# Moving weight loads, x loads and mixes in a fused FFN, attention, FFN kernel on 8 cores

## The edit

It moves work without changing what is computed. `w_fr` and `w_fv` of the second FFN are issued once the transposes of tile 16 have landed. The rows of tiles 8 to 17 change their buffers: tiles 10 to 16 use a fourth one, which lies over `rl32` and the last blocks of `aT`. The fourth block of an attention tile gets its statistics among the Q products and its normalisation ahead of the QK copies. Four r mixes instead of two are made a tile early, save for tiles 2 and 16. The transposes of tiles 2 and 3, and the loads behind them, go ahead of the stores of tiles 0 and 1, and tile 3 is normalised ahead of the k mixes of tile 2. The late loads of tiles 18 on go ahead of the transposes of tile 17.

```diff
+def r_ahead(p):
+    return 1 if p in (2, 2 * NT) else 2
+
+def slots_of(n):
+    if n < NT + 2 or n > 2 * NT + 1:
+        return range(6)
+    return (0, 1, 2, 6) if n <= 2 * NT else range(3)
...
+    xpD = RC[:, 10240:12288].bitcast(F32)
...
-        s = min(range(6 if n < NT + 2 or n >= 18 else 3), key=lambda i: last_q[i])
+        s = min(slots_of(n), key=lambda i: last_q[i])
...
# sync_program
-        for p in range(NPOS):
+        for n in (2, 3):
+            dma_transposes(sy, n)
+            loads_behind(sy, n)
+        stores_ffn(sy, 0)
+        stores_ffn(sy, 1)
+        for p in range(2, NPOS):
             if p == 2 * NT:
-                dma_transposes(sy, 17)
+                banks.wait(sy, ("AV", p - 1, 7))
                 for q in range(72, 4 * NPOS):
                     if late(q):
                         load_xp(sy, q)
+                dma_transposes(sy, 17)
...
+            if p == 11:
+                banks.wait(sy, ("AV", p, 7))
+                load_xp(sy, slot_of.index(6, 52))
...
# gpsimd_program
-        for p in range(NPOS):
+        pool_rstd(g, 2)
+        pool_rstd(g, 3)
+        pool_residual(g, 0)
+        pool_residual(g, 1)
+        for p in range(2, NPOS):
...
+            if p == 2 * NT - 1:
+                banks.wait(g, ("K", p, 7))
+                pool_weights(g, "w_fk", 0)
             for n in stats_tiles(p)[:1]:
                 pool_rstd(g, n)
...
-            if p == 2 * NT - 1:
-                banks.wait(g, ("K", p, 7))
-                pool_weights(g, "w_fk", 0)
-                banks.wait(g, ("Q", p, 7))
-                pool_weights(g, "w_fr", 8192)
...
-            if p in (NT - 1, 2 * NT - 1):
+            if p == NT - 1:
                 banks.wait(g, last_v(p))
-                pool_weights(g, "w_v" if p == NT - 1 else "w_fv", 24576)
+                pool_weights(g, "w_v", 24576)
+            if p == 2 * NT - 1:
+                banks.wait(g, ("Q", p, 7))
+                banks.wait(g, last_v(p))
+                xt_there(g, 2 * NT)
+                pool_weights(g, "w_fr", 8192)
+                pool_weights(g, "w_fv", 24576)
...
# act_ffn
-            if jc < 6:
-                act_mix(s, p, "r", jc + 2)
+            if jc + 2 * r_ahead(p) < 8:
+                act_mix(s, p, "r", jc + 2 * r_ahead(p))
...
-        for i in range(4):
-            if stats:
-                act_norm(s, *stats[i])
-            if i < 2 and seven(p):
-                act_esum(s, p, i)
         if mixes:
             act_mix(s, n, "r", 0)
             act_mix(s, n, "r", 1)
+        for i in range(4):
+            if i < 2 and seven(p):
+                act_esum(s, p, i)
+            if stats:
+                act_norm(s, *stats[i])
+        if mixes:
+            act_mix(s, n, "r", 2)
+            act_mix(s, n, "r", 3)
...
# act_attn
-        if stats:
-            act_norm(s, *stats[2])
+        for m, b in stats[2:]:
+            act_norm(s, m, b)
         for j in list(range(4 * ti, 4 * ti + 4)) + list(range(4 * ti)):
-            if j == 4 * ti + 3 and stats:
-                act_norm(s, *stats[3])
...
# scalar_program
+        for b in range(4):
+            act_norm(s, 3, b)
         for i in range(8):
             act_mix(s, 2, "k", i)
-        for b in range(4):
-            act_norm(s, 3, b)
...
# v_ffn
-        for i in range(8):
+        for i in range(2 * r_ahead(p) - 2, 8):
             v_mixing(v, p, "r", i)
-            if i in (2, 4) and stats and p != 2 * NT:
+            if i in (5, 6) and stats and r_ahead(p) == 2:
                 v_stats(v, *stats.pop(0))
...
+        if mixes:
+            banks.wait(v, ("R", p, 7))
+            v_mixing(v, n, "r", 0)
+            v_mixing(v, n, "r", 1)
         if seven(p):
             v_diff(v, p, 0)
             v_diff(v, p, 1)
...
# v_attn
-            if jc < 3 and stats:
+            if jc < 4 and stats:
                 v_stats(v, *stats[jc])
...
-        if stats:
-            v_stats(v, *stats[3])
...
# vector_program
-        v_stats(v, 3, 0)
-        v_stats(v, 3, 1)
+        for b in range(4):
+            v_stats(v, 3, b)
```

More of the change, by code:

```diff
@@ L217, in build_program @@
     xTb = (xT0, xT1)
-    xp = [b[:] for b in xp3] + [xpA, xpB, xpC]
+    xp = [b[:] for b in xp3] + [xpA, xpB, xpC, xpD]
     def xkT(n):
@@ L240, in build_program @@
     d_w = {n: S("d2_" + n) for n in WN}
-    d_xp = [S(f"d_xp{i}") for i in range(6)]
+    d_xp = [S(f"d_xp{i}") for i in range(7)]
     d_xr = [S(f"d_xr{i}") for i in range(NXR)]
@@ L269, in build_program @@
     slot_of, slot_use, slot_before = [], [], []
-    last_q, count = [-1] * 6, [0] * 6
+    last_q, count = [-1] * 7, [0] * 7
     for q in range(4 * NPOS):
         n = q // 4
-        s = min(range(6 if n < NT + 2 or n >= 18 else 3), key=lambda i: last_q[i])
+        s = min(slots_of(n), key=lambda i: last_q[i])
         slot_of.append(s)
@@ L534, in late @@
     def late(q):
-        return q >= 72 and 0 <= slot_before[q] < 40
+        return (q >= 72 and 0 <= slot_before[q] < 40) or (q // 4 == 13 and slot_of[q] == 6)
     def loads_behind(sy, n):
@@ L603, in sync_program @@
                 sy.wait_ge(d_w["w_v"], 16)
+                sy.wait_ge(act_ka, 8 * NT)
+                load_xp(sy, slot_of.index(6))
             for n in stats_tiles(p)[:1]:
@@ L1148, in vector_program @@
             v_mixing(v, 2, "k", i)
-        for i, (b, h) in enumerate(prod_order(0)):
+        for b, h in prod_order(0):
             v_direct(v, 0, ("V", 0, 2 * b + h), b, h)
-            if i in (1, 3):
-                v_stats(v, 3, 2 + i // 2)
         for b, h in prod_order(1):
```

## The computation

```python
def ffn(x, W_r, W_k, W_v, mu_r, mu_k):          # token mixing with the row before
    xr = mu_r * x + (1.0 - mu_r) * x_prev
    xk = mu_k * x + (1.0 - mu_k) * x_prev
    r = sigmoid(xr @ W_r.T)
    return r * (square(relu(xk @ W_k.T)) @ W_v.T)

def attn(x, ...):                               # linear attention, causal
    q, k, v = split(layer_norm(x) @ qkv_w + qkv_b)
    k = k * sigmoid(layer_norm(x) @ gate_w + gate_b)
    q, k = elu(q) + 1, elu(k) + 1
    return (tril(q @ k.T) @ v) / (sum(q * cumsum(k)) + DEN_EPS)

x = x + 0.5 * ffn(layernorm(x), ...)            # x: (16, 2048, 1024) float32
x = x + attn(layernorm(x), ...)
x = x + 0.5 * ffn(layernorm(x), ...)
```

## Where the time went without the edit

| | before |
|---|---|
| time, median of 3 runs | 1474.5 us |
| time of the profiled execution | 1475.01 us |
| its span on the slowest core (core 0) | 1473.4 us |
| spans of the eight cores | 1446.1 to 1473.4 us |
| TensorE busy | 1341.9 us (91%) |
| VectorE busy | 908.4 us (62%) |
| ScalarE busy | 712.7 us (48%) |
| mean DMA rate | 134 GB/s |
| `w_fk`, `w_fr`, `w_fv` for the second FFN, issue to landing | 19.3, 32.3, 41.3 us |
| one mix on VectorE (`RB<-xT`), on ScalarE (`RC<-xT`) | 748 ns, 713 ns |

### Profiler output for the unedited kernel

The page is one execution under the profiler, slowest core; times in us unless marked ns, Lnnn a source line. Parts: engine busy times, 40 slices in busy tenths (PEclk is TensorE's granted clock), DMA queues, the critical chain, the costliest instruction groups (busy, mean ns, idle before and its releaser), DMA issues.

```text
span 1473.4 us, 21448 instructions; the slowest of 8 cores (1446.1 to 1473.4 us)
## 1 busy us (share of the span) xinstructions
PE 1341.9 (91%) x6464; PEld 610.9 (41%) x6464; DVE 908.4 (62%) x1565; ACT 712.7 (48%) x1122; POOL 197.5 (13%) x374
## 2 busy tenths in 40 slices
PE   3999399999998999999999799999984899999996
PEld 2344134444443444444444344444432344444443
DVE  4743576777657857548157584837415877777665
ACT  5945465776433524315225152514406477667751
POOL 3103122221200100001001010100101212222000
PEclk9999699999999999999999899999996999999998
DMA  8939689767993242331321515140486466776651
GB/s 178 196 89 175 156 202 212 172 180 175 191 216 112 73 97 91 86 115 44 78 80 47 154 44 157 44 129 30 99 160 190 95 171 171 189 201 171 150 147 76
DMA packets 138545, 196.80 MB, mean 134 GB/s; under 512 B 98368, under 2 KB 98368, under 8 KB 137408
## 3 DMA queue, kind: packets, MB, share of 16 engines
q1 hardware_dynamic: 126768, 142.73, 33.9%
q0 software_dynamic: 11664, 52.70, 20.4%
HBM read 143.22 MB, written 50.33 MB: 131 GB/s over the span
## 4 chain that ended last, share of the span: by engine, by line
PE 57%; DVE 11%; DMA 9%; issue 8%; SPq 6%; ACT 6%; POOL 1%; DVEq 0%; ACTq 0%; POOLq 0%
PE ps L332 20%; PE ps L350 15%; PE ps L338 11%; SPq L557 6%; PE ps L482 5%; PE ps L466 4%; DMA RC<-x 4%; ACT RC L729 3%; DMA y1s<-RC 2%; DVE RB L895 2%; DVE RC L959 2%; ACT RC L734 2%; DVE bst L879 2%; PE ps L396 1%; DMA xp<-x 1%
## 5 line engine op out<-in xcount | busy, mean ns | idle before, releaser
L332 PE MATMUL ps<-RB,RW 128*128 128x512 bf16 x1280 | 282.1, 382 | 23.6 <-DVE RB L895 23.6
L338 PE MATMUL ps<-RW,RB 128*128 128x512 bf16 x1088 | 237.4, 379 | 14.9 <-DVE RB L895 14.8
L332 PE MATMUL ps<-xT,RW 128*128 128x512 bf16 x1152 | 249.6, 379 | 0.0
L350 PE MATMUL ps<-RW,RB 128*128 128x512 bf16 x816 | 184.7, 388 | 36.1 <-DVE RB L905 35.9
L332 PEld LDWEIGHTS ps<-RB,RW 128*128 128x128 bf16 x1280 | 126.1, 99 | 177.5 <-issue 28.8
L332 PEld LDWEIGHTS ps<-xT,RW 128*128 128x128 bf16 x1152 | 112.7, 98 | 135.9
L338 PEld LDWEIGHTS ps<-RW,RB 128*128 128x128 bf16 x1088 | 105.5, 98 | 146.5 <-issue 21.4
L786 ACT ACTIVATE RC<-ps,cder 128x512 f32<-128x512 f32 x64 | 44.0, 687 | 249.4 <-PE ps L332 249.4
L895 DVE SCALAR_TENSOR_TENSOR RB<-xT,cols_s,RC 128x512 bf16<-128x512 bf16 x128 | 93.7, 748 | 112.0 <-ACT RC L729 112.0
L635 POOL TENSOR_SCALAR vare<-mv 128x1 f32<-128x1 f32 x96 | 32.7, 340 | 835.5 <-DVE mv L881 834.9
L350 PEld LDWEIGHTS ps<-RW,RB 128*128 128x128 bf16 x816 | 80.6, 99 | 138.5 <-issue 47.0
(11 more groups left out here) (92 smaller groups left out, 1405.4 us busy)
## 6 DMA issues: line engine op xcount, KB each, us to landing
xr<-y1s SPq DMA_DIRECT2D x32, 512.0 KB, 4.9
y2s<-xr SPq DMA_DIRECT2D x32, 512.0 KB, 3.6
RC<-x POOLq DMA_DIRECT2D x28, 512.0 KB, 11.3
y1s<-RC SPq DMA_DIRECT2D x28, 512.0 KB, 8.4
xp<-y1s SPq DMA_DIRECT2D x28, 512.0 KB, 3.6
RC<-y2s POOLq DMA_DIRECT2D x28, 512.0 KB, 9.9
y<-RC SPq DMA_DIRECT2D x28, 512.0 KB, 7.0
xp<-y2s SPq DMA_DIRECT2D x23, 512.0 KB, 5.1
```

The source lines that it names most:

```text
L332: op = t.matmul(out=ps[:], lhsT=w(cc), rhs=act(cc), start=(cc == 0), stop=(cc == 7))
L338: op = t.matmul(out=ps[:], lhsT=act(cc)[:, b * 128:(b + 1) * 128], rhs=rhs(cc, h), start=(cc == 0), stop=(cc == 7))
L350: op = t.matmul(out=ps[:], lhsT=lhs(cc), rhs=w_7[:, slot, cc, :], start=(first and cc == 0), stop=(last and cc == 3), skip_group_check=True)
```

## Timing with the edit

The kernel now needs 3.8% less time.

| | before | after |
|---|---|---|
| median | 1477.55 us | 1420.21 us |
| ratio to before (95% interval) | | 0.962 (0.9563 to 0.9676) |
| span of the profiled execution, slowest core | 1473.4 us (core 0) | 1422.8 us (core 1) |
| mean span of the eight cores | 1463.2 us | 1412.3 us |
| TensorE busy, slowest core | 1341.9 us (91%) | 1342.4 us (94%) |

The median of before was taken again beside the changed kernel, hence 1477.55 us and not 1474.5 us. Some executions are disturbed for reasons outside the kernel and stand outside the ratios, so where a median includes one the ratio is used.

What follows compares the result with a forecast made beforehand. TensorE bounds the kernel, busy 1341.9 of 1473.4 us. Terms 27 + 16 + 9 + 13 - 10 give 55 us at best; 48 us less was forecast, 1426 us, range 1411 to 1446.

Steps and rivals of the forecast that it cites:

- Entry to tile 16: K's 23.6 us wait before tile 16: transposes, freed of the weight load, end near 1062 us; 27 us less.
- Tile 2: V's 24.8 us wait in tile 2: x loads go some 25 us sooner, less normalisation and late sums; 16 us less.
- The 4 us that V would still wait: At V of tile 2, sums were still to end about 4 us late.
- Tile 12: TensorE's 11.3 us idle in tile 12: an earlier fourth block removes about 9 us.
- R's wait: R's 14.8 us of waits, in 13 times, go with four mixes ahead; counted as 13 us less.
- The price: Two mixes ahead of V's first differences cost 0.5 us in each of 11 tiles; first FFN's stores may return 5 us.
- the next wait: Some of the 55 us gained at best would meet a following wait, so 48 us less was forecast.

## Afterwards

### Why the prediction was right or wrong

The change made the kernel faster, 1477.6 to 1420.2 us (ratio 0.962, 0.9563 to 0.9676), against a forecast of 1426 us. The main cause is that two stops of TensorE shrank, in attention and behind it. The entry to tile 16 and tile 16 itself took 22.9 us less in the mean of the cores (19.6 + 3.3), because the transposes of tile 16 no longer ran beside the second FFN's weights (5.4 us for four in place of 42.4 us) and, with a fourth x buffer, began earlier; and tile 12 took 12.9 us less, by that buffer and the earlier fourth block. That is 35.8 of the 50.9 us by which the mean span fell. The first FFN gave only 5.1 us net (17.2 us less in tile 2, 11.3 us more in tiles 3 to 7, 0.8 us more ahead), the second FFN's later tiles 7.5 us, tiles 8 to 11 2.5 us.

- **Entry to tile 16, forecast 27 us less.** Right in kind: 22.9 us. The wait of 23.6 us became 3.7 us, and four transposes were issued within 5.4 us where they had taken 42.4 us. The reason given, the weights in front, is shown: with the weights alone put back the transposes took 38.3 us again. What the step missed is that the fourth x buffer removes most of the same stop. It put the end of the transposes near 1062 us, from their old start; they ended at 1031.8 us. With the weights put back K waited only up to 11.5 us, and that stretch grew by 5.0 us; with the buffer taken away by 1.0 us. The two gains overlap and may not be added. The 4 us missing are mostly a matter of the core: the 23.6 us were the slowest core's, the mean was 21.9 us, and 3.7 us remain.
- **Tile 2, forecast 16 us less.** Measured 17.2 us less in the tile and 0.8 us more ahead. The 4 us that V would still wait are there (4.09 us). Putting that order back cost the tile 16.9 us.
- **Tile 12, forecast 9 us less.** Measured 12.9 us, and 12.8 us came back when the buffer was taken away. The term was mis-sized: the idle time fell as forecast, by 9.5 us on the slowest cores (11.3 to 1.8 us), but I left out that TensorE had also run at a lower clock, 0.93 in that window before and 1.00 after, which made 3.0 us of busy time (65.7 to 62.8 us).
- **R's wait, forecast 13 us less.** R's wait did go, from 14.8 to 2.0 us. In tiles 17 to 23 four early mixes took 7.4 us less than two. In tiles 3 to 7 the 5.8 us of R's waits came back as waits at V.
- **The price, forecast 5 us at V and 5 us in stores.** This is the step that failed. I put the price at V's first differences, 0.5 us in each of 11 tiles, and laid the rest on the stores being reached sooner. At V's differences there was almost none: tiles 17 to 23 gained 7.4 us of the 7.8 us of R's waits. In tiles 3 to 7 four early mixes cost 10.1 us on top of the 5.8 us that they saved at R. The price came through the engine that was not limiting. ScalarE's normalisations moved behind two mixes and a copy, so transposes and x loads moved too, up against the residual additions, which landed in 12.1 us in place of 10.8 us; in TensorE's chain at tile 4 an addition and the store behind it, which frees the buffers of the next R outputs, took 24.7 us in place of 21.5 us. With two early mixes and only ScalarE's order moved tiles 3 to 7 took 6.8 us more and the kernel 1420.6 us in place of 1411.9 us, and the waits at R and V there were 13.0 us, as long as with four early mixes (12.9 us), against 8.4 us. That the x loads are what slows the additions fits the order of issue, but was not tested by itself. The time gained at tile 2 explains 4.4 us of the loss in tiles 3 to 7 at most: with tile 2 late again, tiles 3 to 7 still took 214.1 us, against 207.2 us before.
- **What four early mixes are worth in the whole kernel** stays open. With two in their place, and VectorE's statistics of tile 2 put back, the kernel took 1411.9 us and its mean span was 7.0 us shorter. But 5.0 us of the 7.0 us are the statistics in tile 2, where the number of early mixes is the same, and the other stretches differ by 2.0 us in sum, less than the 3.5 us by which tiles 3 to 7 vary between kernels with the same code there.
- **What the forecast did not see: the gate weights.** The waits stand in tiles 3 to 6, the four tiles that each load 1 MB of them, and not in tile 7 or, but for about 1.8 us in tile 19, in tiles 17 to 23, which have the same four mixes. With those loads issued behind the R products the V waits of tiles 3 to 7 fell from 12.9 to 3.0 us, the stores there landed in 7.5 us in place of 8.4 us, and the kernel took 1408.8 us with all four mixes in place, its slowest execution (1409.7 us) below the fastest of the changed kernel (1414.0 us).
- **The 4 us at V of tiles 2 and 16**, which the forecast had for tile 2, were not run alone. In these two tiles all four blocks' statistics stand between the last r mix and the sums of the weights; with two of the blocks put back among tile 2's r mixes its V waited 1.1 us and the tile took 5.0 us less, with ScalarE's order as changed or as before, while V of tile 16, where they stayed, waited 4.1 us as in the kernel after. So these 4 us are a price of VectorE's order and not of the tile.

The total landed within 6 us of the forecast although one step failed, and that is partly luck, because errors met: 4 us less than forecast at the entry to tile 16, 4 us more at tile 12. R's 13 us, the price of 10 us and the 7 us held back for "the next wait" come to a loss of 4 us; measured were 7.5 us less in tiles 17 to 23 and 11.3 us more in tiles 3 to 7, also a loss of 4 us, with the price where the forecast had not looked.

On the DMA side the Trainium skill, "DMA: Bandwidth & Descriptors", section "Queues, rings and completion order", says that each DMA engine goes round-robin between the queue rows it has work for, packet by packet. The trace agrees as far as it goes: with GpSimd's weights in flight the four transposes on SyncE's queue took 38.3 us in place of 5.4 us, though the two queues are not the same. On the slower V, the Trainium skill, "TensorE: Matmul & The Clock Gate", section "Part 1: The HAM clock gate (the "warmup" mystery)", says that the array's clock is gated by how busy it has been, at half or full rate. The traces agree: 56 V products took 12.0 to 12.4 us after waits of up to 1.9 us and, but for two cases (12.0 us after 3.1 us, 12.25 us after 2.95 us), 13.5 to 15.2 us after waits of 2.8 us or more; tiles 3 and 4 of the slowest core, with waits of 5.2 and 5.6 us, had a granted clock of 0.93, tile 7 without a wait 1.00.

### What to carry to other kernels

An operation put ahead on an engine with time to spare still moves everything behind it, and what it moves may be the issue of transfers; look up what each delayed instruction releases before calling the delay free. Two remedies for one stop do not add: undo each alone before giving it a value. Large loads with no near deadline belong behind the transfers that the next product waits for, and a wait on a product can hold them there. Before a stretch's difference of a few microseconds gets a cause, look how far the same stretch differs between kernels that are equal in it; here it was 3.5 us. And a row that sums waits over a whole span can rise without costing anything: ScalarE's R outputs waited 37.7 us for stores with TensorE waiting at V, and 38.7 us without.

### What the runs showed that I had not expected

- Where large weight loads were in flight, single transpositions took 28 and 30 us of the chain: four took 42.4 us before, 38.3 us with the weights alone put back, and 5.4 us with none in flight.
- The order of an engine's program can hold back a load that has long been free to go: `w_fk` was issued 45 us ahead of the end of tile 15's AV products before (1054.30 of 1099.30), behind a wait for statistics of the next tile, and 77 us ahead of it after (1000.60 of 1077.51).
- After a wait of 4 to 5.8 us at V the 56 products behind it took 13.6 to 15.2 us in place of 12.25 us, on all cores of the kernel after, so a stop there is dearer than its length by 1.4 to 2.9 us.
